# Zero warm-up, router logits on column groups, and rows reloaded pair by pair

## What was changed

- The warm-up is 10 matmuls on a tile of zeros that VectorE sets at the start, in place of 16 transposes of the identity.
- The order of the first loads differs: `slot_i` goes second on the sync queue, and one part of `condW` moves between the queues.
- ScalarE copies a transposed tile whole into `xtT_whole`, and makes the split part from that; the lower part is formed one tile later. The logits read the whole tiles in float32: four column groups of 32 hold the four parts of the sum, which `both` (now 128 rows) adds.
- The condition's bias is added for both tiles of a pair in one place.
- For each pair of tiles the number of blocks that hold its higher rows is worked out; higher rows are reloaded pair by pair, behind the lower rows, and `SyncE` reads all counts into registers ahead of the loads of `x`.
- The tail's additions go tile by tile: lower, higher, shared.

```diff
@@ -34,7 +34,7 @@
 IC = SHARED // P
 HALF = T // 2
 XCHUNKS = GROUPS_L + 1
-WARM_UP = 16
+WARM_UP = 10
...
@@ -337,8 +343,9 @@
                              xT.rearrange("(g i) p k t -> g p i k t", i=2)[g][:, tiles]).then_inc(xT_in[c], 16)
 
             load_xT(0)
+            sp.dma_start(slot_i[:], seq_slot).then_inc(seq_in, 16)
             load_xT(1)
-            sp.dma_start(condW_raw[:, 2, :], condWT[2]).then_inc(condW_in[2], 16)
+            sp.dma_start(condW_raw[:, 3, :], condWT[3]).then_inc(condW_in[3], 16)
...
+            sp.wait_ge(low_known, 1)
+            first = low_at(sp)
+            low_counts = stored(sp, LOW_STORED_AT, LOW_BLOCKS)
+            counts = [stored(sp, STORED_AT + n * Y_RING, LOW_BLOCKS) for n in range(TILES // 2)]
             for i in range(TILES):
                 sp.wait_ge(y_copied, UNROLL + i)
                 sp.dma_start(x_sb[:, i, :], x[i * P:(i + 1) * P, :]).then_inc(x_in, 16)
 
...
-            sp.wait_ge(low_known, 1)
-            first = low_at(sp)
-            low_counts = stored(sp, LOW_STORED_AT, LOW_BLOCKS)
-            counts = stored(sp, STORED_AT, FULL)
...
-            for s in range(Y_RING):
-                sp.wait_ge(y_scattered[s], counts[s])
-                sp.sem_inc(rows_stored, 1)
-            sp.wait_ge(rows_stored, Y_RING)
             for n in range(TILES // 2):
-                sp.dma_start(high_sb[:, 2 * n:2 * n + 2], by_tile[1][:, 2 * n:2 * n + 2]).then_inc(high_in[n], 16)
+                for s in range(Y_RING):
+                    sp.wait_ge(y_scattered[s], counts[n][s])
+                    sp.sem_inc(rows_stored[n], 1)
+                sp.wait_ge(rows_stored[n], Y_RING)
+                sp.dma_start(low_tiles(first, TILES + 2 * n, 2).rearrange("p (i d) -> p i d", i=2),
+                             by_tile[1][:, 2 * n:2 * n + 2]).then_inc(high_in[n], 16)
...
             gather_lora(1)
-            for e in (0, E):
-                pool.affine_select(out=both[:], in_=both[:], compare_op=ALU.not_equal, fill=1.0, base=-e,
-                                   pattern=[[-1, E]], channel_multiplier=1).then_inc(pool_step, 1)
-                pool.wait_ge(pool_step, 8 + e // E)
+            pool.affine_select(out=tmp[:], in_=tmp[:], compare_op=ALU.not_equal, fill=1.0, base=0,
+                               pattern=[[-E, TILES], [-1, E]], channel_multiplier=1).then_inc(pool_step, 1)
...
             def hi_lora(g):
                 act.wait_ge(loraA_turned, g + 1)
-                if g >= 2:
-                    act.wait_ge(lh_done, g - 1)
-                act.copy(loraA_sb[:, g % 2], bank[5][:].rearrange("p (k r) -> p k r", k=KC)).then_inc(loraA_copied, 1)
+                if g >= 1:
+                    act.wait_ge(lh_done, g)
+                act.copy(loraA_sb[:], bank[5][:].rearrange("p (k r) -> p k r", k=KC)).then_inc(loraA_copied, 1)
...
             def hi_xtT(i):
                 act.wait_ge(xt_turned, i + 1)
                 n, t = i * P // HALF, i * P % HALF
-                act.copy(xtT_split[n][0][:, :, t:t + P],
-                         bank[2 + i % 2][:].rearrange("p (k t) -> p k t", k=KC)).then_inc(xtT_hi, 1)
+                if i >= 2:
+                    act.wait_ge(lgT_done, i // 2)
+                    act.wait_ge(xtT_done, i - 1)
+                act.copy(xtT_whole[i % 2][:], bank[2 + i % 2][:].rearrange("p (k t) -> p k t", k=KC)).then_inc(xt_whole, 1)
+                act.wait_ge(xt_whole, i + 1)
+                act.copy(xtT_split[n][0][:, :, t:t + P], xtT_whole[i % 2][:]).then_inc(xtT_hi, 1)
...
                 act.wait_ge(lgT_done, q + 1)
-                act.activation(lgT[:], bank[6][0:2 * E, 0:2 * P], ACT.Identity, bias=rb_col[:, 0:1]).then_inc(lgT_copied, 1)
-            for k in (0, 1, 3):
+                act.activation(lgT[:], bank[6][:, 0:2 * P], ACT.Identity, bias=rb_col[:, 0:1]).then_inc(lgT_copied, 1)
+
+            for k in range(KC - 1):
                 act.dma_start(condW_raw[:, k, :], condWT[k]).then_inc(condW_in[k], 16)
-                if k == 0:
-                    act.dma_start(slot_i[:], seq_slot).then_inc(seq_in, 16)
             hi_condW(0)
             act.wait_ge(xT_in[0], 16)
             act.copy(xT_split[0][0][:, 0, 0:KC // 2], xT_raw[:, 0, 0, 0:KC // 2]).then_inc(first_hi, 1)
+            act.copy(xT_split[0][0][:, 0, KC // 2:], xT_raw[:, 0, 0, KC // 2:]).then_inc(xT_hi, 1)
             hi_condW(1)
-            act.copy(xT_split[0][0][:, 0, KC // 2:], xT_raw[:, 0, 0, KC // 2:]).then_inc(xT_hi, 1)
             hi_xT(1)
...
+            dve.memset(lhT_sb[:, 0:P], 0.0).then_inc(zeros_ready, 1)
...
+                if i >= XT_RING:
+                    dve.wait_ge(xt_stored[i % XT_RING], 16 * (i // XT_RING))
+                dve.tensor_tensor(xt_place(i), cond_bank(i)[:], condb_sb[:], ALU.add).then_inc(xt_ready, 1)
+
             def lo_xtT(i):
                 dve.wait_ge(xtT_hi, i + 1)
                 n, t = i * P // HALF, i * P % HALF
-                rest(xtT_split[n][1][:, :, t:t + P], bank[2 + i % 2][:].rearrange("p (k t) -> p k t", k=KC),
-                     xtT_split[n][0][:, :, t:t + P], xtT_done)
+                rest(xtT_split[n][1][:, :, t:t + P], xtT_whole[i % 2][:], xtT_split[n][0][:, :, t:t + P], xtT_done)
 
             lg = bank[6][:, 2 * P:3 * P].rearrange("p (i e) -> p i e", e=E)
...
             lo_condW(0)
             dve.wait_ge(first_hi, 1)
             rest(xT_split[0][1][:, 0, 0:KC // 2], xT_raw[:, 0, 0, 0:KC // 2], xT_split[0][0][:, 0, 0:KC // 2], first_done)
-            lo_condW(1)
             dve.wait_ge(xT_hi, 1)
             rest(xT_split[0][1][:, 0, KC // 2:], xT_raw[:, 0, 0, KC // 2:], xT_split[0][0][:, 0, KC // 2:], xT_done)
+            lo_condW(1)
             lo_xT(1)
...
             mask_lh(0)
+            dve.wait_ge(pool_step, 8)
+            dve.tensor_reduce(both[:], tmp[:].rearrange("p j e -> p e j"), AX.X, ALU.add).then_inc(both_ready, 1)
...
             for i in range(TILES):
-                dve.wait_ge(cond_done, i + 1)
-                if i >= XT_RING:
-                    dve.wait_ge(xt_stored[i % XT_RING], 16 * (i // XT_RING))
-                dve.tensor_tensor(xt_place(i), cond_bank(i)[:], condb_sb[:], ALU.add).then_inc(xt_ready, 1)
+                if i % 2 == 0:
+                    add_cond(i)
+                    add_cond(i + 1)
                 if i in (3, 5, 7):
                     shift_logits((i - 3) // 2)
                 if i in (4, 6):
@@ -800,9 +816,10 @@
                     lo_lora(g)
                 if i % 2 == 1 and g < GROUPS_L:
                     mask_lh(g)
-                lo_xtT(i)
                 if i % 2 == 0 and g + 2 < XCHUNKS:
                     lo_xT(g + 2)
+                if i >= 1:
+                    lo_xtT(i - 1)
                 if i in (3, 4):
                     dve.wait_ge(sw12_hi, i - 2)
...
             choose(PAIRS - 2)
             shift_logits(PAIRS - 1)
             choose(PAIRS - 1)
+            lo_xtT(TILES - 1)
             hidden(0)
...
-            then(dve.tensor_scalar(nused_f[:], ends[0:1, E - 1:E], 1.0 / P, None, ALU.mult))
-            then(dve.tensor_scalar(low_base[:], padded[0:1, :], 0, None, ALU.is_gt))
-            then(dve.tensor_tensor(low_base[:], low_base[:], base[0:1, :], ALU.mult))
-            then(dve.tensor_reduce(low_slots[:], low_base[:], AX.X, ALU.max))
+            LAST, LOW = TILES // 2 - 1, TILES // 2
+            then(dve.tensor_scalar(used[:], padded[0:1, :], 0, None, ALU.is_gt))
+            then(dve.tensor_tensor(low_base[:], used[:], base[0:1, :], ALU.mult))
+            then(dve.tensor_tensor(need_e[:], rank[0:1, 2:TILES:2, :], used[:].unsqueeze(1).to_broadcast([1, LAST, E]), ALU.mult))
+            then(dve.tensor_reduce(need[:, LOW:], low_base[:], AX.X, ALU.max))
+            then(dve.tensor_reduce(need[:, 0:LAST], need_e[:], AX.X, ALU.max))
+            then(dve.tensor_copy(need[:, LAST:LOW], ends[0:1, E - 1:E]))
+            then(dve.tensor_scalar(need_i[:], need[:], float(P - 1), None, ALU.add))
+            then(dve.tensor_scalar(need_i[:], need_i[:], P.bit_length() - 1, None, ALU.arith_shift_right))
             then(dve.tensor_tensor(upper_empty[:], ends[0:1, E - 1:E], ends[0:1, E // 2 - 1:E // 2], ALU.is_equal))
-            then(dve.tensor_scalar(low_f[:], low_slots[:], 1.0 / P, None, ALU.mult))
-            then(dve.tensor_scalar(stored_i[:, 0], slots_back[:], nused_f[:, 0:1], None, ALU.add))
-            then(dve.tensor_scalar(stored_i[:, 1], slots_back[:], low_f[:, 0:1], None, ALU.add))
-            dve.tensor_scalar(eid[0:1, STORED_AT:STORED_AT + 2 * Y_RING], stored_i[:].rearrange("p a s -> p (a s)"),
+            then(dve.tensor_copy(need[:], need_i[:]))
+            then(dve.tensor_tensor(stored_i[:], need[:].unsqueeze(2).to_broadcast([1, STAGES, Y_RING]),
+                                   slots_back[:].unsqueeze(1).to_broadcast([1, STAGES, Y_RING]), ALU.add))
```

(140 more changed lines are left out.)

## The computation

```python
xt = x @ W.T + b + 2.0 * (x @ A[slot].T) @ B[slot]          # rank 16, slot per sequence
logits = xt @ router_w + router_b
scores = softmax(logits) + router_bias
# 4 groups of 4 experts: keep the 2 groups with the largest maximum, then the 2 best experts
gate[t, idx] += scores[t, idx]
y = sum_e gate[:, e] * ((silu(xt @ w1_e + b1_e) * (xt @ w2_e + b2_e)) @ w3_e + b3_e)
z = (silu(xt @ sw1 + sb1) * (xt @ sw2 + sb2)) @ sw3 + sb3
out = x + y + z
```

## Where the time went without the edit

| | before |
|---|---|
| median of 3 runs | 158.55 us (157.78 to 160.24) |
| the profiled execution's own time | 159.32 us |
| its span in the profile | 157.6 us |
| PE (TensorE matmul) busy | 144.3 us, 92% |
| DVE (VectorE) busy | 89.3 us, 57% |
| ACT (ScalarE) busy | 65.6 us, 42% |
| POOL (GpSimd) busy | 54.2 us, 34% |
| PE's share of the chain that ended last | 63% |
| DVE's share of that chain | 12% |
| ACT copy of 128x512 from PSUM (L610) | 586 ns each |

### Its profile

The page is one execution under the profiler, slowest core; times in us unless marked ns, Lnnn a source line. Parts: engine busy times, 40 slices in busy tenths (PEclk is TensorE's granted clock), DMA queues, the critical chain, the costliest instruction groups (busy, mean ns, idle before and its releaser), DMA issues.

```text
span 157.6 us, 2960 instructions
## 1 busy us (share of the span) xinstructions
PE 144.3 (92%) x954; PEld 113.2 (72%) x955; DVE 89.3 (57%) x225; ACT 65.6 (42%) x130; POOL 54.2 (34%) x69
## 2 busy tenths in 40 slices
PE   3887999999989999999999999999998999799980
PEld 3665676876767778898898788788776878388740
DVE  0492456177788579998814464454132231689990
ACT  3460362154541334027878465656383653300000
POOL 7392201000000020407443765757463747330000
PEclk9999999999999999999999999999999999999997
DMA  5979986999989299953552548667866499937993
GB/s 155 348 232 403 375 274 195 336 387 402 414 319 348 101 345 400 387 189 110 156 133 67 200 141 249 216 257 263 242 194 247 98 241 405 379 151 259 324 357 130
DMA packets 16672, 41.09 MB, mean 261 GB/s; under 512 B 2353, under 2 KB 2353, under 8 KB 16529
## 3 DMA queue, kind: packets, MB, share of 16 engines
q1 hardware_dynamic: 11248, 23.33, 41.7%
q0 software_dynamic: 3776, 12.59, 24.5%
q10 hardware_dynamic: 1632, 4.98, 8.5%
HBM read 31.98 MB, written 8.91 MB: 260 GB/s over the span
## 4 chain that ended last, share of the span: by engine, by line
PE 63%; DVE 12%; issue 7%; DMA 5%; ACT 4%; another core or an unknown queue 3%; POOL 2%; DVEq 0%; ACTq 0%; POOLq 0%
PE bank L1010 23%; PE bank L1206 16%; PE bank L1217 9%; DMA lora_raw<-in_lora,lora_row 5%; PE bank L1191 4%; DVE x_sb L961 3%; DVE x_sb L974 3%; PE bank L1086 2%; PE bank L1066 2%; DVE x_sb L969 2%; PE bank L1043 1%; PE bank L1076 1%; PE bank L1097 1%; PE bank L1181 1%
## 5 line engine op out<-in xcount | busy, mean ns | idle before, releaser
L1206 PE MATMUL bank<-xgT_sb,w_now 128*128 128x128 f32 x288 | 35.2, 275 | 0.0
L1206 PEld LDWEIGHTS bank<-xgT_sb,w_now 128*128 128x128 f32 x288 | 33.7, 192 | 0.6 <-issue 0.5
L463 POOL DMA_INDIRECT xg_sb<-xt_rows,slot_tok x22 | 21.3, 968 | 13.3 <-issue 5.2
L899 DVE SCALAR_TENSOR_TENSOR hT_sb<-bank,b_now,glT_sb 128x128 f32<-128x128 f32 x18 | 6.3, 350 | 34.5 <-PE bank L1206 15.6
L469 POOL DMA_INDIRECT y_rows<-y_ring,slot_row x18 | 19.2, 1067 | 18.7 <-DVE y_ring L907 16.6
L1217 PE MATMUL bank<-w_sb,hT_sb 128*128 x36 | 18.9, 607 | 2.2 <-DVE hT_sb L899 2.2
L618 ACT COPY w_now<-w_sb 128x1024 f32 x18 | 18.9, 1048 | 0.8 <-issue 0.8
L610 ACT COPY xgT_sb<-bank 128x512 f32<-128x512 f32 x18 | 10.5, 586 | 19.4 <-PE bank L1191 10.2
L1191 PEld LDWEIGHTS bank<-ident,xg_sb 128*128 128x128 f32 x72 | 8.9, 141 | 8.0 <-issue 7.9
L1010 PE MATMUL bank<-condW_h,xT_h 128*128 128x512 f32 x31 | 13.4, 434 | 1.0 <-DVE condW_l L706 1.0
L907 DVE COPY y_ring<-bank 128x512 f32<-128x512 f32 x18 | 12.3, 685 | 2.6 <-PE bank L1217 1.9
(11 more groups left out here) (174 smaller groups left out, 245.7 us busy)
## 6 DMA issues: line engine op xcount, KB each, us to landing
w_sb<-in_w SPq DMA_DIRECT2D x8, 1024.0 KB, 9.8
w_sb<-in_w ACTq DMA_DIRECT2D x2, 2048.0 KB, 16.2
xt_rows<-xt_ring SPq DMA_DIRECT2D x8, 256.0 KB, 4.5
x_sb<-in_x SPq DMA_DIRECT2D x8, 256.0 KB
low_sb<-y_rows SPq DMA_DIRECT2D x4, 512.0 KB
high_sb<-y_rows SPq DMA_DIRECT2D x4, 512.0 KB, 5.5
out<-x_sb SPq DMA_DIRECT2D x8, 256.0 KB, 3.4
xT_raw<-in_xT SPq DMA_DIRECT2D x3, 512.0 KB, 6.8
```

What stands on the lines that cost most here:

```text
L463: pool.indirect_dma_start(xg_sb[:, b % 4, :], None, xt_rows, bass.IndirectOffsetOnAxis(ap=slot_tok[:, b:b + 1], axis=0)).then_inc(gathered ...
L899: dve.scalar_tensor_tensor(out=hT_sb[:, s % 2, :], in0=up_bank(s)[:, 0:P], scalar=b12_now[:, s % 2, 1:2], in1=glT_sb[:, s % 2, :], op0=ALU ...
L1206: mm = pe.matmul(half[:, 0:P], w12_now[:, s % 2, (2 * k + m) * INTER:(2 * k + m + 1) * INTER], xgT_sb[:, s % 2, k, :], start=(k == 0), sto ...
```

## Measured

The kernel now needs 1.6% less time.

The changed kernel takes 156.64 us (median of 10 runs, 155.35 to 158.50), the kernel before 159.25 us (10 runs, 157.78 to 161.11). The ratio is 0.9842, 95% interval 0.9792 to 0.9892: faster by 1.6%, about 2.5 us. The forecast was 156.0 us, between 153.8 and 158.6.

A forecast was written before the change was run, and what follows sets the result against it. Until the experts, nearly unbroken TensorE work was taken as the bound, then about 58 us of unchanged expert blocks and a tail. 158.55 - 1.7 - 0.4 + 0.4 - 0.5, and some 0.3 us of small waits, gave 156.0 us, between 153.8 and 158.6.

The forecast's parts named there:

- ScalarE's second copy: Before the experts: ScalarE copies each tile twice, about 0.6 us more per tile; 0.4 us given back near 47 us.
- 0.3 us of small waits: Last term of the sum, given no place in the kernel: some 0.3 us, by which the forecast reaches 156.0 us.
- The start should not move: Start: TensorE waits until the gather lands at 14.94 us; the loads ahead are the same bytes, so no gain.
- The logits: Before the experts: a pair's matmuls estimated at 0.5 us, from 0.93; 0.4 less in each of four pairs, 1.7 us gained.
- The bias for both tiles at once: Conditions: one add for both tiles takes the second add from behind other VectorE work; 0.4 us gained.
- 0.5 us at most: Tail: reloads and stores come earlier, but VectorE and TensorE have no less to do; gain 0.5 us at most.
- The experts' stretch: Expert blocks after the head: about 58 us that the change leaves alone.

## Review

### Why the prediction was right in its sum, and where its terms were off

The forecast of 156.0 us, 2.55 us less than the 158.55 us it started from, met 156.64 us against 159.25: a ratio of 0.9842, about 2.5 us. The main cause is a shorter head (all that comes before the experts), in two parts. From the first LoRA transpose to the matmul that counts the choices TensorE needs 44.75 us in place of 46.1: 1.35 us, the same within 0.1 us in every profile that has the new logits without a further edit there. And the start ends earlier through the order of the first loads: the first LoRA transpose begins at 13.96 to 14.74 us in five profiles with the new order, at 14.98 to 17.51 us in four with the old one (means 14.3 and 16.2).

That the sum came out is in part luck. It put the earlier start, the second step of the logits (0.6 us gained) and a longer stretch of the experts (1.0 us lost, in the mean of the profiles) at nothing, and ScalarE's second copy 0.7 us too low; these errors go against each other. Of its 0.3 us of small waits no run shows anything by itself.

**"The start should not move" failed.** The step was that the gather of the LoRA rows lands at the same time because the same bytes go ahead of it. The order counted. Three loads changed place: `slot_i`, from which the gather's addresses are made, went from ScalarE's queue to SyncE's, and two parts of `condW`, the third and the fourth, exchanged queues (not one part, as the list of changes has it). So the second part of `condW` went from third to second on ScalarE's queue. The gather is now issued at 5.5 to 6.0 us, not at 6.3 to 6.8, and the cast of that second part begins at 5.3 to 5.6 us, not at 7.1 to 8.5. In the one profile that the forecast had, TensorE waited 1.14 us for the gather anyway, so this part looked free; in two others with the old order TensorE stood 2 us before that part and then had a granted clock of 0.50 and 0.56 from 12 to 15 us. With the load order alone put back, the first LoRA transpose moved from 14.74 to 15.48 us and the clock was at 0.50 from 9 to 12 us; with the warm-up alone put back the transpose was at 14.57 us and the clock at 1.00 in that stretch. That is one profile each, and the old warm-up may still cost something: with it, products from 6.7 to 7.9 us started 0.43 us apart, and a wait of 1.42 us for the gather hid that. Over all recorded runs, 24 of 35 with the old load order had a mean granted clock of 0.99 or less, and 5 of 40 with the new one. Which of the moved loads does it was not tried.

**The logits gained what was forecast, and more.** Their first step went from 0.93 to 0.58 us per pair, 1.4 us in all (1.7 forecast, by an estimate of 0.5 us each). The second step, which adds the four parts of the sum, was not priced; it gave 0.6 more. TensorE's rows of it and of the product that follows, before:

```profile
32.88 0.61 PE L1097 MATMUL bank<-both,lgT 32*128 32x16 f32 x4
33.42 0.50 PE L1010 MATMUL bank<-condW_h,xT_h 128*128 128x512 f32 x1
```

and after:

```profile
31.93 0.51 PE L1110 MATMUL bank<-both,lgT 128*128 128x16 f32 x4
32.29 0.49 PE L1024 MATMUL bank<-condW_h,xT_h 128*128 128x512 f32 x1
```

From its start to the next product it takes 0.36 us on 128 rows, 0.54 on 32 rows; the four pairs give 0.18, 0.18, 0.09 and 0.17 us. The Trainium skill says in "TensorEngine Tiling (Array Packing)", Key Properties, that a change of the tiling mode drains TensorE; the trace agrees as far as the stage that no longer uses 32 rows is the shorter one, but no run here isolates the drain. The Trainium skill gives on the same page, in Theoretical Speedup, up to four times for a dimension of at most 32; here eight float32 matmuls of 128 columns take 0.58 us on column groups, and eight of as many columns 1.79 us on the whole array (the experts' products), 3.1 times.

**The bias for both tiles at once gained its 0.4 us**, as forecast: the condition's second LoRA part starts 0.68 us earlier, of which the start gives 0.27.

**What ScalarE's second copy takes back was mis-sized**: 0.4 us forecast, 1.1 measured, as what the other terms leave of the 1.35 us. Of it 0.9 is the wait before the last pair's LoRA (0.5 us before, 1.4 after); the rest was not traced. The place was forecast, the way was not: it was priced as ScalarE's own delay. In fact VectorE waits 1.19 us, not 0.26, for a ScalarE cast that now comes behind the copy, and all that VectorE does after that is late; with the copy put behind the cast, and nothing else changed, the stretch up to the counting matmul fell from 44.75 to 43.48 us. So, by that one profile, this stretch could have gained 2.6 us, and kept 1.35.

**The tail's "0.5 us at most" fits the profiles, with 0.2 us, but is not settled.** The step was that neither VectorE nor TensorE has less to do there. VectorE has the same 21 passes: 16.7 to 16.8 us in the two profiles before, 16.5 us in the changed kernel. But with the old reload and order put into the changed kernel, the additions waited 1.2 us for the rows and took 17.9 us, and the ratio was 0.992 (0.986 to 0.998) in place of 0.984 (0.979 to 0.989). So in the changed kernel the reload by pairs may be worth up to 1.2 us; the intervals overlap, and the wait was seen in one profile. The changed tail alone, on the kernel before, gave a ratio of 1.017 (0.995 to 1.040), so it shows no gain by itself.

Half of the difference between the two spans compared first, 1.16 us, was the last store, which the forecast did not name. Most of it belongs to one profile: it took 3.67 us there, 2.70 in a second profile of the same kernel, 2.45 with the old tail in the changed kernel, and 2.4 to 2.5 in all six profiles with the new tail, with the stores bunched at the end as well. The median store still took 3.2 to 3.4 us in the three profiles with the old tail and 2.2 to 2.9 us in the others; why is open.

**The experts' stretch** was taken as fixed. It lies between 57.1 and 60.3 us in nine profiles, 58.2 in the mean of three with the old logits and 59.2 in the mean of six with the new ones. What makes the difference is not shown. The trace puts waits of up to 4.2 us of VectorE and ScalarE there down to "another core or an unknown queue", but their sum does not follow the length: 4.7 us in the profile with 57.1 us, 23.7 us in one with 58.1 us. Whether an earlier start makes the stretch longer is open.

### What to carry to other kernels

Order the first loads by who stands first in the compute queue; one profile can hide what this is worth, since the part that waits differs from run to run. When a copy is added to an engine that is half idle, look at what stands behind it: here one VectorE instruction that waited for the cast behind the copy held up all that VectorE had to do after it. Split a kernel at a few fixed instructions and compare the lengths of the stretches over several profiles before believing a difference of 1 us between two spans.

### What the runs showed of the hardware

- TensorE's granted clock fell to 0.50, the level of 1.2 GHz, after three products and 1.95 us of idleness, from 7.8 to 9.7 us, and came back only after some 6 us of products at a distance of 0.43 us; in another profile of the same kernel a wait of 1.03 us in the same place left it at 1.00, and so did a wait of 1.41 us, after six products, in two profiles with the new load order. The Trainium skill describes the two levels in "TensorE: Matmul & The Clock Gate", Part 1, and says there that the number of matmuls at the lower level when a kernel starts varies from run to run; the distances of 0.43 and 0.23 us, nearly two to one, agree with the two levels.
- A load of 256 KB issued 0.5 us later on its queue (1.72 in place of 1.24 us), behind a load of 2 KB, had its cast begin 1.5 to 3.1 us later (7.1 to 8.5 in place of 5.3 to 5.6 us). The order of the other queue changed with it, so which queue is the cause stays open.
- The last of eight stores of 256 KB was done 2.51 us after the last addition when the eight were issued over 10.5 us, and 2.43 us after it when they were issued within 7.0 us; in the kernel before, with eight within 7.9 and 8.0 us, it was 3.67 and 2.70 us.
